# Sparse expert slots counted in halves of 128, and a routing chain placed one item sooner

**Profiler page.** The page is one execution under the profiler, slowest core; times in us unless marked ns, Lnnn a source line. Parts: engine busy times, 40 slices in busy tenths (PEclk is TensorE's granted clock), DMA queues, the critical chain, the costliest instruction groups (busy, mean ns, idle before and its releaser), DMA issues. The chain is left out here.

```text
span 1924.4 us, 42825 instructions
## 1 busy us (share of the span) xinstructions
PE 1625.3 (84%) x14384; PEld 1268.6 (66%) x14385; DVE 1277.3 (66%) x3983; ACT 853.0 (44%) x1592; POOL 907.9 (47%) x1253
## 2 busy tenths in 40 slices
PE   2788799999993788888888888887369899999996
PEld 2576699998972445555555555554258699989995
DVE  6687333333359389999999999999957433333356
ACT  3765444444433434444444444443544344444442
POOL 1325344444412467777777777777300244444410
PEclk9998899999995899999999999999569899999998
DMA  9601222222236388999989999899352121221236
GB/s 181 225 1 36 81 98 93 95 95 88 87 100 196 86 222 228 234 225 228 218 228 232 231 225 225 221 232 230 70 184 102 34 64 62 65 65 62 57 103 178
DMA packets 208505, 273.65 MB, mean 142 GB/s; under 512 B 78896, under 2 KB 185904, under 8 KB 204016
## 3 DMA queue, kind: packets, MB, share of 16 engines
q1 hardware_dynamic: 191744, 226.00, 44.8%
q0 software_dynamic: 16624, 45.91, 7.7%
HBM read 149.70 MB, written 122.16 MB: 141 GB/s over the span
## 5 line engine op out<-in xcount | busy, mean ns | idle before, releaser
L546 PE MATMUL psum<-work,expert_weights 128*128 128x256 f16 x5280 | 629.1, 277 | 21.9 <-POOL expert_weights L65 9.8
L546 PEld LDWEIGHTS psum<-work,expert_weights 128*128 (+1 forms) x5280 | 523.2, 99 | 92.9 <-issue 14.4
L1304 PE MATMUL psum<-gate_weights,work 128*128 128x272 f16 (+1 forms) x3840 | 481.6, 270 | 7.0 <-POOL work L1585 3.7
L972 DVE SCALAR_TENSOR_TENSOR work<-work,psum 128x512 f32<-128x512 f32 x220 | 151.0, 686 | 377.7 <-ACT work L741 377.3
L1304 PEld LDWEIGHTS psum<-gate_weights,work 128*128 128x128 f16 x3840 | 314.7, 98 | 120.7 <-issue 62.8
L1073 POOL DMA_INDIRECT work<-token_rows,tokens_of_slots x156 | 152.8, 979 | 386.0 <-PE psum L472 256.7
L561 PE MATMUL psum<-expert_weights,work 128*128 (+1 forms) x2640 | 325.2, 273 | 2.1 <-DVE work L978 2.1
L741 ACT ACTIVATE work<-psum 128x512 f32<-128x512 f32 x220 | 130.8, 595 | 352.9 <-PE psum L546 352.3
L978 DVE TENSOR_TENSOR work<-work 128x512 f16<-128x512 f32 x220 | 163.8, 744 | 168.8 <-ACT work L748 168.8
L561 PEld LDWEIGHTS psum<-expert_weights,work 128*128 128x128 f16 x2640 | 253.4, 98 | 31.5 <-issue 1.8
L1469 ACT ACTIVATE expert_weights<-psum 128x544 f32<-128x544 f32 x256 | 159.5, 623 | 202.4 <-PE psum L1337 202.4
(11 more groups left out here) (179 smaller groups left out, 1495.6 us busy)
## 6 DMA issues: line engine op xcount, KB each, us to landing
gates<-expert_weights SPq DMA_DIRECT2D x128, 576.0 KB, 6.5
expert_weights<-gates SPq DMA_DIRECT2D x128, 576.0 KB, 7.4
work<-expert_outputs SPq DMA_DIRECT2D x64, 256.0 KB, 3.3
expert_weights<-in_w SPq DMA_DIRECT2D x18, 512.0 KB, 10.5
split_weights<-expert_weights SPq DMA_DIRECT2D x18, 512.0 KB, 2.7
expert_weights<-split_weights SPq DMA_DIRECT2D x1, 9216.0 KB, 36.7
token_rows<-gate_weights SPq DMA_DIRECT2D x2, 4096.0 KB, 14.6
expert_weights<-in_W_a POOLq DMA_DIRECT2D x17, 256.0 KB, 4.5
```

Source lines behind the costliest of these rows:

```text
L546: last = pe.matmul(ps[:, h, c * ITEM:(c + 1) * ITEM], g.wf[:, bass.ds(wbase + off, P)], xt[par][:, lx, k], start=(i == 0), stop=(i == 5))
L1304: last = pe.matmul(out, left[:, l, k], right[r][:, k], start=(i == 0), stop=(i == 5))
```

**Starting point.**

| | value |
|---|---|
| median of three runs | 1924.82 us |
| profiled execution: its time, its span | 1926.45 us, 1924.4 us |
| TensorE matmul busy | 1625.3 us (84%) |
| VectorE busy | 1277.3 us (66%) |
| ScalarE busy | 853.0 us (44%) |
| GpSimd busy | 907.9 us (47%) |
| up matmuls (line 546) | 5280, 629.1 us |
| down matmuls (line 561) | 2640, 325.2 us |

**Computes.**

```python
def _L0_ffn_ref(x, router_w, experts_bias, w1, w3, w2, sw1, sw3, sw2):
    xf = x.reshape(-1, d)
    shared_out = einsum('tsh,shd->td', silu(xf @ sw1) * (xf @ sw3), sw2)
    logits = xf @ router_w.T + experts_bias
    rw, sel = jax.lax.top_k(logits, 2)             # 2 of 8 experts
    rw = softmax(rw)
    ...
    eo = silu(g) * u                               # g, u: x @ w1[e], x @ w3[e]
    moe_out = einsum('te,teh,ehd->td', cw, eo, w2)
    return moe_out + shared_out

x = x + 0.5 * ffn(layernorm(x))
x = x + attention(layernorm(x))    # gates by softmax, a scan over 512 steps
x = x + 0.5 * ffn(layernorm(x))
```

**Patch.** The 8192 pairs are now cut so that each expert has whole items of 256 slots and, if its rest calls for it, one item of 128. There are places for 32 whole items and 7 half items, in place of 39 whole ones. A half item transposes, multiplies, copies, gathers and scatters 128 rows only. The routing computes the slots accordingly, with more small operations on VectorE; it counts whole items by `count > 256 j + 128`, and what lies beyond an expert's whole items is moved to its half item. The routing steps stand one item sooner: the search of the best experts and the membership come ahead of item 0. In the end of attention the last output's transposes and copies come two or three steps later.

```diff
-SPARSE = 2 * BATCH * TIME // ITEM + NE - 1
+WHOLE = 2 * BATCH * TIME // ITEM
+HALVES = NE - 1
+SPARSE = WHOLE + HALVES
+RANKS = SPARSE + 1 + HALVES
-SLOT_TILES = SPARSE * ITEM // P
+SLOT_TILES = 2 * WHOLE + HALVES
...
-                                off = o + k * HID + (2 * h + c) * P
-                                last = pe.matmul(ps[:, h, c * ITEM:(c + 1) * ITEM], g.wf[:, bass.ds(wbase + off, P)],
-                                                 xt[par][:, lx, k], start=(i == 0), stop=(i == 5))
+                                last = pe.matmul(ps[:, h, c * ITEM:c * ITEM + width], g.wf[:, bass.ds(wbase + off, P)],
+                                                 xt[par][:, lx, k, 0:width], start=(i == 0), stop=(i == 5))
...
-                        for s in range(2):
+                        for s in range(width // P):
                             off = o + (2 * h + c) * D
...
             item(0, 0, ws, None, lambda: shared_rows(1, 1), nothing)
+            ranks()
             item(1, 1, ws, ws, lambda: shared_rows(2, 2), nothing)
-            ranks()
...
-                if n >= 5:
-                    tokens_of_slots(2 * (n - 5))
-                    tokens_of_slots(2 * (n - 5) + 1)
+                if n in (4, 5):
+                    tokens_of_slots(2 * (n - 4))
+                    tokens_of_slots(2 * (n - 4) + 1)
...
+                then(dve.tensor_scalar(whole_end, ntile, float(ITEM), None, ALU.mult))
+                then(dve.tensor_tensor(odd, count, whole_end, ALU.is_gt))
+                then(dve.tensor_tensor_scan(odd_end, odd, prod[:, 0:NE], 0.0, ALU.add, ALU.add))
+                then(dve.scalar_tensor_tensor(out=move, in0=tend, scalar=2.0, in1=odd_end, op0=ALU.mult, op1=ALU.add))
+                then(dve.tensor_scalar(move, move, -float(P), float(P * SLOT_TILES), ALU.mult, ALU.add))
...
+                then(dve.tensor_tensor(beyond3, slot3, whole_end.unsqueeze(1).broadcast_to((P, TILES, NE)), ALU.is_ge))
+                then(dve.tensor_tensor(beyond3, beyond3, move.unsqueeze(1).broadcast_to((P, TILES, NE)), ALU.mult))
...
+                then(dve.tensor_tensor(slot_of, slot_of, beyond, ALU.add))
...
-            item(0, 0, None, (best_logits, best_experts))
-            item(1, 1, 0, (members, None))
-            item(2, 0, 1, (shares, counts))
-            item(3, 1, 2, (slots, tiles))
+            best_logits()
+            best_experts()
+            members()
+            item(0, 0, None)
+            item(1, 1, 0, (counts, slots))
             places()
-            item(4, 0, 3, (lambda: one_hots(0), lambda: one_hots(1)))
-            item(5, 1, 4, (None, lambda: one_hots(2)))
-            item(6, 0, 5, (lambda: one_hots(3), decode))
+            item(2, 0, 1, (tiles, shares))
+            item(3, 1, 2, (lambda: one_hots(0), lambda: one_hots(1)))
+            item(4, 0, 3, (None, lambda: one_hots(2)))
+            item(5, 1, 4, (lambda: one_hots(3), decode))
+            item(6, 0, 5)
...
-                    if i == 9:
+                    if i == 7:
                         pool.wait_ge(inv_ok, PAIRS // CHUNK)
...
-                if n == by_act - 1:
+                if n == by_act + 1:
                     pe.wait_ge(o_sb, last - LAG_A + 1)
                     out_transpose(last, turned_slot(last - LAG_O))
-                if n == by_act:
+                if n == by_act + 2:
                     pe.wait_ge(ot_full, last - LAG_A + 2)
                     out_product(last + 1, product_slot(last + 1 - LAG_A))
...
-                if n == by_act - 1:
+                if n == by_act + 1:
                     out_columns(k + 1, turned_slot(k + 1))
-                if n == by_act:
+                if n == by_act + 3:
                     output(k + 1, product_slot(k + 1))
```

More of the change, by code:

```diff
@@ L125, in constants @@
         pool.iota(g.iota_i[:, 0:NE], pattern=[[1, NE]], base=0, channel_multiplier=0).then_inc(self.made, 1)
[L126 to L128 removed]
+        pool.iota(g.iota_i[:, NE:NE + SHARED], pattern=[[ITEM, SHARED]], base=P, channel_multiplier=0).then_inc(self.made, 1)
+        c = NE + SHARED
+        pool.iota(g.iota_i[:, c:c + WHOLE], pattern=[[1, WHOLE]], base=0, channel_multiplier=0).then_inc(self.made, 1)
+        pool.iota(g.iota_i[:, c + WHOLE:c + SPARSE + 1], pattern=[[1, (HALVES + 1) // 2], [0, 2]], base=WHOLE,
+                  channel_multiplier=0).then_inc(self.made, 1)
+        pool.iota(g.iota_i[:, c + SPARSE + 1:c + RANKS], pattern=[[-1, HALVES]], base=HALVES - 1,
+                  channel_multiplier=0).then_inc(self.made, 1)
+        c += RANKS
         pool.iota(g.iota_i[:, c:c + TILES], pattern=[[P, TILES]], base=-BATCH * TIME // 2,
@@ L142, in copies @@
         g = self.g
-        dve.wait_ge(self.made, 12)
-        c = NE + SHARED + SPARSE
+        dve.wait_ge(self.made, 14)
+        c = NE + SHARED + RANKS
         dve.tensor_copy(g.iota, g.iota_i[:, 0:c])
@@ L404, in ffn @@
         ntile, tend, count = temp(NE), temp(NE), temp(NE)
-        passed = temp(SPARSE * NE)
+        passed = temp(RANKS * NE)
+        beyond = temp(256)
+        whole_end, odd, odd_end, move = temp(NE), temp(NE), temp(NE), temp(NE)
         ediff = temp(32)
@@ L442, in ffn, with transfers, columns_of @@
         fetched_earlier = 0 if first else TILES // FETCHES
-        scatters = [2 * 16 * len(range(r, SPARSE, 2)) for r in range(2)]
+        def transfers(n):
+            return 2 * 16 * (min(n, WHOLE + n % 2) // 2) + 16 * (max(n - WHOLE, 0) // 2)
+        def columns_of(n):
+            return range(2 * n, 2 * n + 2) if n < WHOLE else range(WHOLE + n, WHOLE + n + 1)
+        scatters = [transfers(SPARSE + 1), transfers(SPARSE)]
         piece = [w[:, 3072:3072 + PART], g.late[:, 8192:8192 + PART]]
@@ L461, in ffn, with chunks @@
         items_of_round = SHARED // len(rounds)
+        def chunks(v, width):
+            return v if width == ITEM else v.rearrange("p (c t) -> p c t", t=ITEM)[:, :, 0:width]
         block = ctx.enter_context(nc.Block())
@@ L466, in _, with transposes @@
         def _(pe):
-            def transposes(src, bank, done):
+            def transposes(src, bank, done, tiles=2):
                 for l in range(2):
                     for k in range(KD):
-                        for s in range(2):
+                        for s in range(tiles):
                             last = pe.transpose(bank[:, l, k, s * P:(s + 1) * P], src((s * 2 + l) * D + k * P), g.ident16)
@@ L531, in sparse_rows, with half_rows, up @@
                 transposes(lambda c: rows[par].bitcast(F16)[:, c:c + P], tbank[0], t_done)
-            def up(gi, par, h, wbase):
+            def half_rows(n):
+                pe.wait_ge(rows_sp[n % 2], transfers(n + 2))
+                pe.wait_ge(xt_ok, early + n)
+                transposes(lambda c: rows[n % 2].bitcast(F16)[:, c:c + P], tbank[0], t_done, 1)
+            def up(gi, par, h, wbase, width):
                 m = 2 * gi + h
@@ L567, in down, with item @@
                 last.then_inc(dn_done, 1)
-            def item(gi, par, wu, wd, rows_next, y_free):
-                up(gi, par, 0, wu)
+            def item(gi, par, wu, wd, rows_next, y_free, width=ITEM, width_behind=ITEM):
+                up(gi, par, 0, wu, width)
                 rows_next()
@@ L573, in item @@
                     y_free()
-                    down(gi - 1, 1 - par, 0, wd)
-                up(gi, par, 1, wu)
+                    down(gi - 1, 1 - par, 0, wd, width_behind)
+                up(gi, par, 1, wu, width)
                 if wd is not None:
-                    down(gi - 1, 1 - par, 1, wd)
+                    down(gi - 1, 1 - par, 1, wd, width_behind)
             ws = NE * WEXP
@@ L627, in _ @@
                 before = cur
-            with pe.Fori(0, (SPARSE - 5) // 2) as q:
+            with pe.Fori(0, (WHOLE - 4) // 2) as q:
                 n = 2 * q + 3
@@ L642, in _, with half_ahead @@
                 item(gi + 1, 0, expert(0), cur, ahead_of_odd, lambda: pe.wait_ge(y_sp, n - 1))
+            def half_ahead(n):
+                half_rows(n)
+                load_expert(n, n % 2)
+            n, gi = WHOLE - 1, early + WHOLE - 1
+            before, cur = expert(0), expert(1)
+            item(gi, 1, cur, before, lambda: half_ahead(WHOLE), lambda: pe.wait_ge(y_sp, n - 2))
+            before, cur = cur, expert(0)
+            item(gi + 1, 0, cur, before, lambda: half_ahead(WHOLE + 1), lambda: pe.wait_ge(y_sp, n - 1), P)
@@ new lines, in _, with half_of_even, half_of_odd @@
+            with pe.Fori(0, (HALVES - 3) // 2) as q:
+                m = 2 * q + WHOLE + 1
+                before, cur = expert(0), expert(1)
+                def half_of_even():
+                    pe.wait_ge(rows_sp[0], q * 16 + transfers(WHOLE + 4))
+                    pe.wait_ge(xt_ok, early + m + 1)
+                    transposes(lambda c: rows[0].bitcast(F16)[:, c:c + P], tbank[0], t_done, 1)
+                    load_expert(m + 1, 0)
+                def half_of_odd():
```

(101 more changed lines are left out.)

12 lines of the change are left out of this document (6 added, 6 removed).

**Outcome.** The edit saved 2.5% of the run time.

| | before | after |
|---|---|---|
| median | 1925.39 us (4 runs, 1924.46 to 1926.6) | 1878.35 us (4 runs, 1875.44 to 1878.51) |
| ratio | | 0.9752, 95% interval 0.9735 to 0.9769 |
| profiled execution: its span | 1924.4 us | 1873.6 us |
| TensorE matmul busy | 1625.3 us (84%) | 1583.5 us (85%) |
| VectorE busy | 1277.3 us (66%) | 1268.6 us (68%) |

A forecast was written before the change was run, and what follows sets the result against it. The prediction took TensorE to bound the kernel where the sparse items run; 1924.8 less 49 us for half items plus 4 us for routing gave 1880, put at 1878 us for some chance of a faster pace, range 1866 to 1890.

The forecast's parts named there:

- What bounds the sparse stretch: Sparse items: TensorE bounds the kernel there, busy 50.00 of 50 us, 8.26 us an item.
- The saving of a half item: Sparse items on TensorE: narrow products at 68 ns save 3.5 us an item, 49 us over fourteen half items.
- such a case: Half items on TensorE: instruction issue holds the products at 90 ns, so the saving is 34 us.
- the faster pace: Half items on TensorE: narrow products at 54 ns, half of 109, would save 59 us.
- The routing order: Routing chain on VectorE, started an item sooner but ahead of item 0: with added operations, 2 us lost in each part.
- this wait: Routing chain: TensorE's 2.2 us wait for the first gathered rows, which the chain's earlier start should clear.
- The added small operations: Routing on VectorE: about eleven more operations of 0.2 to 0.4 us, some 2.5 us a part.
- The late copies: Drain at the end of attention: later copies counted as nothing, within 2 us.
- The rival of no gain: Half items keep 8.26 us, held by register load, gather or scatter; longer routing remains: about 1930 us; chance of slower 0.02.

**Why the prediction was right in its sum and wrong in two of its terms.**

The time came out at 1878.35 us where 1878 was forecast, but that is luck: the sum held by two errors that cancel. The half items brought some 14 to 16 us less than forecast, and the routing steps with their added operations some 16 to 19 us more. The main cause of the gain of 47 us is that seven items of each part have half the rows: with the old routing order and the old copies the kernel gained 28.5 us. The earlier routing steps brought 16.0 us on top, the late copies 1.4 us. That is 45.9 us; these runs were timed apart from the first ones, and the two times of the kernel before differ by 1.2 us.

**What bounds the sparse stretch.** Right for whole items: TensorE is busy 50.00 of 50 us before and after, 8.26 us an item. Half items are held by something else, the issue of instructions, with the register operations among them.

**The saving of a half item: 3.5 us forecast, about 2.3 us measured. This step failed.** The measured number is (28.5 + 1.5 + 2.7) / 14, with the cost of the added operations given back; the stretches of sparse items and those behind them give 35.2 / 14 = 2.5. The forecast took 68 ns for a product of 128 columns from weight loads of transposes, 49 us in all. That divides the time from the first load's start to the last one's end by eight, and so counts the last load at its whole length, not at its spacing. The products of the same transposes are in the trace before, and from start to start eight take 0.44 us, 55 ns each:

```profile
1600.28 0.61 PE L472 MATMUL psum<-identity,work 128*128 128x128 f16 x8
1600.72 1.47 PE L561 MATMUL psum<-expert_weights,work 128*128 x12
```

The forecast also says that no row has a product of 128 columns; the trace before has 768 of them in attention (line 1304). The array does a narrow product in 56 ns: with the weight offsets of half items fixed, the 24 products of a stage took 1.34 us, a half item 4.21 us, and the sparse stretches were 27.9 us shorter than before in each part (315.6 to 287.7), 4.0 us an item. But with offsets worked out from a register, TensorE's queue carries out 16 register operations of 46 ns in each 24 products, one every 127 ns, and these products then take 1.94 to 2.11 us. The main cause of the gain falling short is that arithmetic: taking it out of the half items alone brought the kernel from 1878.35 to 1855.22 us. The forecast named such a case (issue at 90 ns a product, 34 us saved), but leaned to the faster pace in its sum; the sparse stretches and what follows them gave 35.2 us. The kernel before had as many of these operations, 40 in an item. At one every 127 ns that is 5.1 us, an estimate from that spacing: less than the 8.26 us of a whole item, and more than the 4.21 us of a half item without them. The half items alone, with the operations they add to the routing, took the kernel to 1895.69 us from 1924.2 us, and in that comparison they are 28.5 us of the change.

The Trainium skill, page "TensorE: Matmul & The Clock Gate", section "Wait — 56ns, not 53.3ns?", gives 55.6 ns from start to start for back-to-back products of 128 columns at the full clock; the 55.8 ns with fixed offsets agree. The section "Back-to-back issue gap" of the page gives about 81 ns for a stream of weight loads and products of that width. Here a stream with one weight load to each product ran at 55.8 ns, so the measurement decides, and among these half items 81 ns appeared only with register operations between.

**The routing order: 4 us lost forecast, with the added operations; 12 to 15 us won. This step failed, and in sign.** The measured number is 16.0 less 4.2 us for the operations, or the 4.3 and 10.6 us of the two routing stretches. For the order by itself the forecast leaves 1 us won, against 16.0. The forecast said that the search ahead of item 0 leaves TensorE with nothing to do, and asked what TensorE loses, but not what VectorE did in the old place. VectorE idled 10.8 us there, before its first product, in each part (10.7 us in the first). The search and membership, 9.0 us, went into that gap and put off the first product by 0.8 us. Putting the old order back cost 16.0 us (1894.33 us); moving the search alone ahead again won 9.8 us of it (1884.5 us). In the second part the search ahead took away TensorE's wait of 4.3 us for the membership, and the same matmuls took 2.7 us less at a mean granted clock of 0.94 in place of 0.91, a term that the forecast did not have. The rest comes from a chain that ends an item sooner: TensorE's wait of 3.4 us for the first gathered rows vanished. That the chain's start would clear this wait (2.2 us before) was right. In the first part the one-hot matrices were ready 13.3 us sooner, but TensorE then waited 8.0 us for GpSimd's preparing of the expert weights, and the first sparse result came only 4.3 us sooner.

**The added small operations: 2.5 us a part forecast.** Right in kind and about right in size: 1.5 to 2.7 us a part, by the two routing stretches with the half items alone against before.

**The late copies: nothing forecast, within 2 us.** Right: 0.6 us in their stretch, and 1.4 us between two medians whose runs overlap. TensorE's wait for head outputs was the same before and after, 19.1 and 19.0 us.

**The rival of no gain.** A half item did not keep the whole pace of 8.26 us. Its mechanism, a hold outside the array, was there in part: 6.4 us a half item rather than 4.2. It was none of the holds that the forecast named (a register load, a gather, a scatter), all of which stay with fixed offsets, but the arithmetic on the offsets.

**What to carry to other kernels.**

When tiles are made narrower, the cost that is fixed per instruction comes to light: before counting on half the time, count the register operations in the engine's queue and set them beside the time of the narrow work. Here 16 operations, one every 127 ns, were free among 24 products of 256 columns (2.6 us) and cost 0.6 to 0.8 us among 24 of 128 (1.34 us). Take the spacing of such operations from the trace, not only their length. And when a chain on one engine bounds a stretch, look first for the idle time of that same engine just ahead of it: a step whose inputs are there already can run in it for next to nothing. Here the search, some 7 us in each part, brought 9.8 us in all when it was moved into the gap. And look for the next limit behind it: in the first part it was another engine's preparing of weights.

**What was not expected of the hardware.**

Register operations for addresses go through TensorE's queue. Each is recorded with 46 ns, but they start 127 ns apart, and that is the pace of narrow products (16 of them: 2.0 us; 24 products: 1.94 and 2.11 us). The first two narrow stages of the second part still took 1.34 us each, as with fixed offsets, and the third 1.60 us:

```profile
1747.19 1.50 PE L575 MATMUL psum<-work,expert_weights 128*128 128x128 f16 x24
1748.53 0.39 PE L496 MATMUL psum<-identity,work 128*128 128x128 f16 x4
1748.75 1.47 PE L590 MATMUL psum<-expert_weights,work 128*128 x12
1750.06 1.50 PE L575 MATMUL psum<-work,expert_weights 128*128 128x128 f16 x24
1751.40 1.47 PE L590 MATMUL psum<-expert_weights,work 128*128 x12
1752.71 1.65 PE L575 MATMUL psum<-work,expert_weights 128*128 128x128 f16 x24
```

It is as if instructions issued while wide products ran were there in advance; how many is not measured. By this a single narrow stage between wide ones would have hidden the cost, which no run here tried. A weight load for each product did not slow products of 128 columns: 56 ns each.
